# Routing weights applied on token partitions in the two feed-forward stages of an eight-core Flamingo block

## The chip, the cores and the metric

The kernel runs on the 8 cores of one Trainium2 chip. Every core gets all inputs and computes the same code for its own 128 of the 1024 tokens; nothing is exchanged. The metric is the device time of the slowest core in microseconds. The profile is of one execution, on the slowest core. Engines: PE is TensorE (matrix products; PEld are its weight loads), DVE is VectorE, ACT is ScalarE, POOL is GpSimd, SP issues the DMAs.

## The reference

Four residual steps run one after the other. The first and third are attentions over 6404 context rows and are not touched. The other two are mixtures of experts:

```python
# first feed-forward, T tokens, E=64 experts of F=64, D=128
shared = silu(xf @ Ws_up) @ Ws_down
aff = xf @ centroids.T
_, idx = top_k(aff + expert_biases, 8)
w = sigmoid(take_along_axis(aff, idx, axis=1))
w = w / (sum(w, -1, keepdims=True) + 1e-8)
cw = zeros((T, E)).at[arange(T)[:, None], idx].add(w)
h = silu(einsum('td,edf->etf', xf, W_up))
routed = einsum('etd,te->td', einsum('etf,efd->etd', h, W_down), cw)
x = x + tanh(g_ffn[0]) * (shared + routed)      # xf = layernorm(x)

# second feed-forward, E=8 experts of F=512
cw = softmax(x @ w_router) * softmax(x @ w_gating / 0.1)
cw = cw / (sum(cw, -1, keepdims=True) + 1e-9)
h = silu(einsum('bsh,ehf->ebsf', x, w_gate)) * einsum('bsh,ehf->ebsf', x, w_up)
out = einsum('ebsh,bse->bsh', einsum('ebsf,efh->ebsh', h, w_down), cw)
```

## The kernel before

`build` runs five parts in order: prologue, slot attention (to about 478 us), `first_ffn`, `cross_attention` (about 509 to 844 us), `second_ffn`. Each part is a block: five engine programs that meet at its end, so a part starts when the one ahead is done on all engines. Within a block the order on each engine is the order of the program, and semaphores written out by hand tie the engines together.

Both feed-forward parts begin with `OwnNorm` (L963 on): VectorE takes statistics of the 128 token rows (L980, L981), ScalarE a root, VectorE scales the rows (`n_rows`, L985), TensorE transposes them (L992), ScalarE copies the result to `xo_t` (L1000), features on partitions, tokens along the free dimension. Meanwhile TensorE runs nine idle products on zeros (`keep_awake`, L61). After the transpose it multiplies by the centroids (L1164) or the router matrix (L1219) and gets the scores with tokens on the partitions. From these VectorE works out the routing weights, in the first part by L1180 (bias), L1181 to L1183 (the eight best as a mask), L1185 to L1187 (sigmoid times mask), L1188 to L1192 (normalized, into `weigh`); in the second by L1236 to L1249.

`Experts` then does the experts in chunks of 128 inner columns, taken in groups of up to four. The first part has 33 chunks (two experts of 64 in each, the last holds the shared expert) in 9 groups; the second has 32 chunks in 8 groups, one group for each expert. The method `tensor` holds three steps a group:
- `up` (L1057): for each chunk a product with the weights as the stationary operand, so that the inner columns come out on the partitions and the tokens along the free dimension; two products a chunk in the second part (gate and up).
- `spread` (L1065, L1066): since a routing weight belongs to a token and an expert, it has to be brought to the same layout. `weigh` is transposed (L1082), split into an FP16 high and low part (L1108 on ScalarE, L1118 on VectorE), and multiplied by a 0/1 selection mask `pick`, which repeats the weights of a chunk over the partitions. That is two FP16 products a chunk in the first part and two an expert in the second.
- `down` (L1072): for each chunk a product with `h` as the stationary operand, all chunks summed in one PSUM bank.

ScalarE applies Silu to each group (`inner`, L1113), VectorE multiplies in the second part by the other half (L1123), then by the spread weights (`h`, L1132), and at the end adds the bank, times the tanh of the gate, to `x` (L1134). TensorE's order is down(g), up(g + ahead), spread(g + 2), with up four groups ahead in the first part and two in the second. GpSimd writes the masks at the start of each part (`gpsimd`: memsets L1031 to L1039, affine selects L1046). An FP32 product of 128 columns is two PE instructions in the trace. SP loads the weights of the second part (6 MB) while the first part runs (L1154).

Of the kernel before, what the change touches and what calls it, by code (L numbers as in the profile page):

```python
# [14 lines left out]
P = 128  # L15
D = 128
# [946 lines left out]
class OwnNorm:  # L963
# [30 lines left out]
    def scalar(self, act, bank):  # L994
# [3 lines left out]
        act.preload_act_table(ACT.Exp)  # L998
        act.wait_ge(self.turned, self.use)
        act.activation(self.k.xo_t[:, :], self.k.ps[:, bank, 0:TO], ACT.Copy).then_inc(self.ready, 1)  # L1000


class Experts:

    UP, UP2, PICK, Y, CW_BANK = 0, 2, 4, 6, 7

    AHEAD = {True: 2, False: 4}  # L1010

    def __init__(self, k, scope, tag, w, loaded, npick, gate):
        self.k, self.w, self.loaded, self.gate, self.tag = k, w, loaded, gate, tag
        self.nch, self.nw = w.shape[1], w.shape[2] // P
        self.gated = self.nw == 3
        self.ahead = self.AHEAD[self.gated]
        self.groups = [range(c, min(c + GT, self.nch)) for c in range(0, self.nch, GT)]
        self.pick = k.sb(f"{tag}_pick", [P, npick, P], FP16, scope)
        self.pick_parts = [(0, npick)] if self.gated else [(0, self.ahead * GT), (self.ahead * GT, npick)]
        self.weigh = k.sb(f"{tag}_weigh", [P, P], FP32, scope)  # L1020
        self.cw = k.sb(f"{tag}_cw", [P, 2, TO], FP16, scope)
        self.inner = k.sb(f"{tag}_inner", [P, 2, 512], FP32, scope)
        self.gated_in = k.sb(f"{tag}_gated", [P, 2, 512], FP32, scope) if self.gated else self.inner
        self.h = k.sb(f"{tag}_h", [P, 2, 512], FP32, scope)
        self.weigh_zero, self.weigh_ready, self.pick_zero, self.pick_ready, self.cw_turned, self.cw_hi, self.cw_ready = (
            k.sem(f"{tag}_{n}") for n in ("weigh_zero", "weigh_ready", "pick_zero", "pick_ready", "cw_turned", "cw_hi", "cw_ready"))
        self.up_ready, self.spread, self.in_ready, self.g_ready, self.h_ready, self.down_done = (
            k.sem(f"{tag}_{n}") for n in ("up", "spread", "in", "g", "h", "down"))

    def gpsimd(self, pool):  # L1030
        pool.memset(self.weigh[:, :], 0.0).then_inc(self.weigh_zero, 1)  # L1031
        if not self.gated:

            pool.wait_ge(self.weigh_zero, 1)
            pool.memset(self.weigh[:, E0:E0 + 1], 1.0).then_inc(self.weigh_zero, 1)

        for n, (lo, hi) in enumerate(self.pick_parts):
            pick = self.pick[:, lo:hi, :]
            pool.memset(pick, 0.0).then_inc(self.pick_zero, 1)  # L1039
            pool.wait_ge(self.pick_zero, n + 1)  # L1040
            if self.gated:
                base, pattern, view = 0, [[-1, E1], [0, P]], pick
            else:
                per = P // F0
                base, pattern, view = -per * lo, [[-per, hi - lo], [-1, per], [0, F0]], pick.rearrange("p c (e f) -> p c e f", e=per)
            pool.affine_select(out=view, in_=view, compare_op=ALU.not_equal, fill=1.0, base=base, pattern=pattern,  # L1046
                               channel_multiplier=1).then_inc(self.pick_ready, 1)

    def tensor(self, pe, norm):
        k, ps, w, nw, groups = self.k, self.k.ps, self.w, self.nw, self.groups  # L1050

        def up(g):
            if g >= self.ahead:
                pe.wait_ge(self.h_ready, g - self.ahead + 1)
            for s, c in enumerate(groups[g]):
                for m in range(nw - 1):
                    ins = pe.matmul(ps[:, (self.UP, self.UP2)[m] + g % self.ahead, tile(s)], w[:, c, tile(m)], k.xo_t[:, :],  # L1057
                                    start=True, stop=True)
            ins.then_inc(self.up_ready, 1)

        def spread(g):

            for s, at in enumerate([g] if self.gated else groups[g]):
                o = ps[:, self.PICK + g % 2, tile(s)]
                pe.matmul(o, self.pick[:, at, :], self.cw[:, 0, :], start=True, stop=False)  # L1065
                ins = pe.matmul(o, self.pick[:, at, :], self.cw[:, 1, :], start=False, stop=True)  # L1066
            ins.then_inc(self.spread, 1)

        def down(g):
            pe.wait_ge(self.h_ready, g + 1)  # L1070
            for s, c in enumerate(groups[g]):
                ins = pe.matmul(ps[:, self.Y, 0:D], self.h[:, g % 2, tile(s)], w[:, c, tile(nw - 1)], start=c == 0,  # L1072
                                stop=c == self.nch - 1)
            ins.then_inc(self.down_done, 1)

        pe.wait_ge(norm.ready, norm.use)
        pe.wait_ge(self.loaded, 16)
        before = self.before_routing()
        for g in range(before):
            up(g)  # L1080
        pe.wait_ge(self.weigh_ready, 1)
        pe.transpose(ps[:, self.CW_BANK, 0:TO], self.weigh[:, :], k.ident[:, :]).then_inc(self.cw_turned, 1)  # L1082
        for g in range(before, self.ahead):
            up(g)
        pe.wait_ge(self.cw_ready, 1)
        pe.wait_ge(self.pick_ready, 1)
        spread(0)
        spread(1)
        for g in range(len(groups)):
            down(g)  # L1090
            if g + self.ahead < len(groups):
                up(g + self.ahead)
            if g + 2 < len(groups):
                if not self.gated and g + 2 == self.ahead:
                    pe.wait_ge(self.pick_ready, 2)
                spread(g + 2)

    def before_routing(self):

        return self.ahead // 2 if self.gated else self.ahead  # L1100

    def scalar(self, act):
        k, ps = self.k, self.k.ps
        act.preload_act_table(ACT.Silu)
        for g, cs in enumerate(self.groups):
            if g == (1 if self.gated else 2):
                act.wait_ge(self.cw_turned, 1)
                act.activation(self.cw[:, 0, :], ps[:, self.CW_BANK, 0:TO], ACT.Copy).then_inc(self.cw_hi, 1)  # L1108
            n = len(cs) * P
# [3 lines left out]
            act.activation(self.inner[:, g % 2, 0:n], ps[:, self.UP + g % self.ahead, 0:n], ACT.Silu).then_inc(self.in_ready, 1)  # L1113

    def vector(self, dve):
        k, ps = self.k, self.k.ps
        dve.wait_ge(self.cw_hi, 1)
        dve.tensor_tensor(self.cw[:, 1, :], ps[:, self.CW_BANK, 0:TO], self.cw[:, 0, :], ALU.subtract).then_inc(self.cw_ready, 1)  # L1118
        for g, cs in enumerate(self.groups):
            n, b = len(cs) * P, g % 2  # L1120
            dve.wait_ge(self.in_ready, g + 1)
            if self.gated:
                dve.tensor_tensor(self.gated_in[:, b, 0:n], self.inner[:, b, 0:n], ps[:, self.UP2 + g % self.ahead, 0:n],  # L1123
                                  ALU.mult).then_inc(self.g_ready, 1)
                dve.wait_ge(self.g_ready, g + 1)
            dve.wait_ge(self.spread, g + 1)
            if g >= 2:
                dve.wait_ge(self.down_done, g - 1)
            h, inner = (m[:, b, 0:n].rearrange("p (c n) -> p c n", n=P) for m in (self.h, self.gated_in))
            weights = (ps[:, self.PICK + b, 0:P].unsqueeze(1).to_broadcast([P, len(cs), P]) if self.gated else  # L1130
                       ps[:, self.PICK + b, 0:n].rearrange("p (c n) -> p c n", n=P))
            dve.tensor_tensor(h, inner, weights, ALU.mult).then_inc(self.h_ready, 1)  # L1132
        dve.wait_ge(self.down_done, len(self.groups))
        return dve.scalar_tensor_tensor(out=k.x[:, 0, :], in0=ps[:, self.Y, 0:D], scalar=k.tg[:, self.gate:self.gate + 1],  # L1134
                                        in1=k.x[:, 0, :], op0=ALU.mult, op1=ALU.add)


def first_ffn(k, scope, a):
# [4 lines left out]
    x = Experts(k, scope, "f0", k.w0, k.ld_w0, CH0, 1)  # L1143
# [457 lines left out]
```

## Time and profile before

| | us |
|---|---|
| median of 3 runs | 879.63 |
| lowest and highest of them | 877.94, 980.79 |
| profiled execution | 877.76 |
| its span, first to last instruction, slowest core | 876.0 |
| spans of the eight cores | 873.1 to 876.0 |
| busy: PE, DVE, ACT, POOL | 823.1, 607.1, 489.0, 472.7 |
| granted TensorE clock, mean, slowest core | 0.992 of full speed |

The page of the profile gives sums over the whole span; the two feed-forward parts are about 30 us each of it, at 478.9 to 508.6 and 844.1 to 874.0. What limits them is read from the timelines of the engines in those stretches. A timeline row has the start in us, the time from the first start to the last end of so many merged instructions, and in brackets the idle time of the engine ahead of it and what released it. Matmuls overlap, so the spacing of two rows, not their durations, gives what an instruction costs TensorE.

### The profile page before, as it was taken

The page shows a single profiled execution, that of the slowest core. Times are in us where ns is not written, and L with a number is a line of the kernel's source. Part 1 is how long each engine was busy: PE and PEld are TensorE (multiplying, and loading weights), DVE is VectorE, ACT ScalarE, POOL GpSimd, SP SyncE. Part 2 cuts the span into 40 slices and gives each one's busy share as a digit, 9 for nine tenths or more (in the row PEclk, how much of TensorE's full clock was granted, in tenths as well). Part 3 has the DMA queues.
Part 4 walks back from the last instruction along what each step waited for, and adds up shares of the span by engine and source line. Part 5 has one row for each costly group of instructions (what it writes and reads, how often), then busy time and mean ns, then how long its engine had stood idle before and what let it go on. Part 6 is the DMA issues. An engine that isn't in the chain of part 4 may idle for free. (4 is left out here: it accounts for less than half of the span.)

```text
span 876.0 us, 16987 instructions; the slowest of 8 cores (873.1 to 876.0 us)
## 1 busy us (share of the span) xinstructions
PE 823.1 (94%) x6264; PEld 497.4 (57%) x6264; DVE 607.1 (69%) x1300; ACT 489.0 (56%) x1006; POOL 472.7 (54%) x587
## 2 busy tenths in 40 slices
PE   3689999999999999999998889999999999999988
PEld 1456766764567667644454867655444444444458
DVE  6769999984999999759996459685666376421144
ACT  4766666666566666569997244434433433444441
POOL 3337777751577777418886206545445545555620
PEclk9899999999999999999999899999999999999999
DMA  7900000000000000000000700000000000000000
GB/s 206 285 12 2 2 1 3 1 2 1 1 1 2 2 2 2 1 0 1 1 1 33 257 1 3 1 1 1 1 1 0 1 1 1 1 1 0 1 1 4
DMA packets 11266, 18.39 MB, mean 21 GB/s; under 512 B 944, under 2 KB 10672, under 8 KB 10800
## 3 DMA queue, kind: packets, MB, share of 16 engines
q1 hardware_dynamic: 11184, 17.32, 6.7%
q8 instruction: 49, 0.80, 0.4%
q14 instruction: 33, 0.27, 0.1%
HBM read 17.25 MB, written 0.07 MB: 20 GB/s over the span
## 5 line engine op out<-in xcount | busy, mean ns | idle before, releaser
L1479 POOL TENSOR_TENSOR x_exps_lo<-x_exps 128x512 f16<-128x512 f32 (+2 forms) x204 | 171.0, 841 | 180.3 <-ACT x_exps L1463 140.7
L1463 ACT ACTIVATE x_exps<-ps 128x512 f32<-128x512 f32 (+2 forms) x255 | 130.2, 512 | 181.0 <-PE ps L1396 180.5
L876 POOL TENSOR_TENSOR slot_exps_lo<-slot_exps 128x832 f16<-128x832 f32 (+1 forms) x102 | 157.9, 1548 | 81.2 <-ACT slot_exps L784 81.2
L896 DVE TENSOR_REDUCE slot_mx<-ps 128x1 f32<-128x1024 f32 x153 | 186.0, 1216 | 12.8 <-PE ps L660 12.3
L784 ACT ACTIVATE slot_exps<-ps,slot_nb 128x1024 f32<-128x1024 f32 x153 | 169.0, 1104 | 11.7 <-DVE slot_nb L899 10.3
L1501 DVE TENSOR_REDUCE run_max<-ps 128x1 f32<-128x512 f32 (+1 forms) x208 | 130.5, 666 | 51.8 <-PE ps L1369 49.7
L658 PE MATMUL ps<-slot_qh,ctx_rms_t_hi 128*128 128x512 f16 x306 | 116.2, 380 | 3.8 <-ACT slot_exps L784 3.1
L790 ACT ACTIVATE slot_vh<-ctx_rows,slot_rec 128x129 f16<-128x129 f32 x153 | 61.5, 402 | 103.5 <-DVE slot_rec L907 103.5
L659 PE MATMUL ps<-slot_ql,ctx_rms_t_hi 128*128 128x512 f16 x306 | 116.0, 379 | 0.0
L660 PE MATMUL ps<-slot_qh,ctx_rms_t_lo 128*128 128x512 f16 x306 | 116.0, 379 | 0.0
L913 DVE TENSOR_TENSOR slot_exps_lo<-slot_exps 128x192 f16<-128x192 f32 (+1 forms) x102 | 98.1, 961 | 0.0
L1492 DVE TENSOR_TENSOR x_exps_lo<-x_exps 128x512 f16<-128x512 f32 (+1 forms) x51 | 33.3, 653 | 83.8 <-PE ps L1408 73.0
L1405 PE MATMUL ps<-x_exps,ctx_ln_rows 128*128 128x512 bf16 (+2 forms) x255 | 87.5, 343 | 0.0
L1406 PE MATMUL ps<-x_exps,ctx_ln_rows 128*128 128x512 bf16 (+2 forms) x255 | 87.2, 342 | 0.0
L1396 PE MATMUL ps<-q_shifted_hi,ctx_ln_t 128*128 128x512 f16 (+2 forms) x255 | 85.7, 336 | 0.0
L1408 PE MATMUL ps<-x_exps_lo,ctx_ln_rows 128*128 128x512 f16 (+2 forms) x255 | 85.3, 335 | 0.2 <-POOL x_exps_lo L1479 0.2
L1395 PE MATMUL ps<-q_shifted_lo,ctx_ln_t 128*128 128x512 f16 (+2 forms) x255 | 85.5, 336 | 0.0
L1394 PE MATMUL ps<-q_shifted_hi,ctx_ln_t 128*128 128x512 f16 (+2 forms) x255 | 85.3, 335 | 0.1
L672 PE MATMUL ps<-slot_vl,slot_exps 128*128 128x129 f16 x867 | 75.1, 221 | 6.2 <-POOL slot_vl L869 1.0
L668 PE MATMUL ps<-slot_vh,slot_exps 128*128 128x129 f16 x867 | 74.4, 221 | 0.1
L679 PE MATMUL ps<-slot_vh,slot_exps_lo 128*128 128x129 f16 x867 | 74.4, 221 | 0.0
L1369 PE MATMUL ps<-ctx_ln_t,q_hi 128*128 128x512 f16 (+1 forms) x208 | 69.3, 372 | 1.0 <-ACT q_hi L1442 0.5
(241 smaller groups left out, 1261.7 us busy)
## 6 DMA issues: line engine op xcount, KB each, us to landing
ffn_w<-in_ffn_w SPq DMA_DIRECT2D x1, 6144.0 KB, 21.9
ffn_w<-in_ffn_w SPq DMA_DIRECT2D x1, 4224.0 KB, 21.4
ctx_rows<-in_ctx SPq DMA_DIRECT2D x1, 1024.0 KB, 12.1
ctx_rows<-in_ctx SPq DMA_DIRECT2D x1, 896.0 KB, 10.1
ctx_rows<-in_ctx SPq DMA_DIRECT2D x1, 768.0 KB, 7.8
slot_w<-in_slot_w SPq DMA_DIRECT2D x1, 576.0 KB, 9.0
x_rows<-in_x SPq DMA_DIRECT2D x1, 512.0 KB, 6.7
ctx_rows<-in_ctx SPq DMA_DIRECT2D x1, 512.0 KB, 8.2
```

The lines of the kernel that those rows point to most:

```text
L658: pe.matmul(o, k.pth[:, tile(j)], qh[:, half(h)], start=True, stop=False)
L659: pe.matmul(o, k.pth[:, tile(j)], ql[:, half(h)], start=False, stop=False)
L660: ins = pe.matmul(o, k.ptl[:, tile(j)], qh[:, half(h)], start=False, stop=True)
L784: act.activation(e[:, j % R, :].rearrange("p (h n) -> p h n", h=2), ps[:, b:b + 2, :], ACT.Exp, bias=nb[:, j % R, :], accum_out=sums[:, j ...
L876: pool.tensor_tensor(el[:, q, at], e[:, q, at], top(e[:, q, at]), ALU.subtract).then_inc(el_ready, 1)
L896: m_chain(dve.tensor_reduce(mx[:, q, :], ps[:, b:b + 2, :], AX.XY, ALU.max))
L913: dve.tensor_tensor(el[:, q, at], e[:, q, at], top(e[:, q, at]), ALU.subtract)
L1405: pe.matmul(o, k.n_rows[:, j, 0, :], eh, start=j == 0, stop=False)
L1406: pe.matmul(o, k.n_rows[:, j, 1, :], eh, start=False, stop=False)
L1463: act.activation(e[:, u % R, 0:w], ps[:, u % NSB, 0:w], ACT.Exp).then_inc(exp_done, 1)
L1479: pool.tensor_tensor(el[:, q, 0:w], e[:, q, 0:w], top(e[:, q, 0:w]), ALU.subtract).then_inc(pool_low, 1)
L1501: dve.tensor_reduce(runmax[:, h, g:g + 1], ps[:, bank(use), 0:keys], AX.X, ALU.max).then_inc(side_free, 1)
```

## The change

`Experts` is replaced by `FirstExperts` and `SecondExperts`. The masks, the transpose and the split of the weights, and the spread products are gone in both.

In the first part `up` makes `xo_t` the stationary operand and takes the weights of up to four chunks as one moving operand of 512 columns, so that tokens lie on the partitions. Silu follows as before. VectorE multiplies each expert's 64 columns by the token's weight, which is broadcast along the free dimension from `cw` in SBUF. The result `h` is transposed, one PE transpose a chunk (`turn`), and copied to SBUF by ScalarE (`ht`); `down` uses `ht`. TensorE's order is turn(g), down(g - 1), up(g + 4). The weights are not normalized before use: `cw` holds mask times (tanh(score/2) + 1), twice the sigmoid, and for the shared expert the sum of these plus 2e-8; the reciprocal of that sum times the gate is applied once at the end. ScalarE loads the Silu table in the norm where it loaded Exp, and uses Tanh in place of Exp.

In the second part `up` and `down` keep their layout, but `up` does the four gate products first and signals them, then the four others. Each expert's down products go to a bank of their own (two in turn), and VectorE adds the bank, times the expert's weight (with the gate multiplied in), to `x`, eight times. GpSimd has no program there. The output DMA waits for the eighth addition.

The diff, cut to its core:

```diff
-class Experts:
+class FirstExperts:
+    UP, TURN, Y = 0, 4, 6
+    AHEAD = 4
+    def up(self, pe, g):
+        if g >= self.AHEAD:
+            pe.wait_ge(self.in_ready, g - self.AHEAD + 1)
+        cs = self.groups[g]
+        out = self.k.ps[:, self.UP + g % self.AHEAD, self.cols(g)].rearrange("p (c n) -> p c n", n=P)
+        pe.matmul(out, self.k.xo_t[:, :], self.k.w0[:, cs[0]:cs[-1] + 1, 0:P], start=True, stop=True).then_inc(self.up_ready, 1)
+    def turn(self, pe, g):
+        pe.wait_ge(self.h_ready, g + 1)
+        if g >= 2:
+            pe.wait_ge(self.ht_ready, g - 1)
+        for s, _ in enumerate(self.groups[g]):
+            ins = pe.transpose(self.k.ps[:, self.TURN + g % 2, tile(s)], self.h[:, g % 2, tile(s)], self.k.ident[:, :])
+        ins.then_inc(self.turned, 1)
+    def down(self, pe, g):
+        pe.wait_ge(self.ht_ready, g + 1)
+        for s, c in enumerate(self.groups[g]):
+            ins = pe.matmul(self.k.ps[:, self.Y, 0:D], self.ht[:, g % 2, tile(s)], self.k.w0[:, c, P:2 * P],
+                            start=c == 0, stop=c == CH0 - 1)
+        ins.then_inc(self.down_done, 1)
+    def tensor(self, pe):
+        n = len(self.groups)
+        for g in range(self.AHEAD):
+            self.up(pe, g)
+        for g in range(n + 1):
+            if g < n:
+                self.turn(pe, g)
+            if g >= 1:
+                self.down(pe, g - 1)
+            if g + self.AHEAD < n:
+                self.up(pe, g + self.AHEAD)
+    def scalar(self, act):
...
+        def turned(g):
+            act.wait_ge(self.turned, g + 1)
+            if g >= 2:
+                act.wait_ge(self.down_done, g - 1)
+            act.activation(self.ht[:, g % 2, self.cols(g)], ps[:, self.TURN + g % 2, self.cols(g)], ACT.Copy).then_inc(self.ht_ready, 1)
+        inner(0)
+        for g in range(n):
+            if g + 1 < n:
+                inner(g + 1)
+            turned(g)
+    def vector(self, dve):
...
+            weights = self.cw[:, per * cs[0]:per * (cs[-1] + 1)].unsqueeze(2).to_broadcast([P, per * len(cs), F0])
             dve.tensor_tensor(h, inner, weights, ALU.mult).then_inc(self.h_ready, 1)
         dve.wait_ge(self.down_done, len(self.groups))
 # first_ffn
-            x.gpsimd(pool)
+            pool.memset(x.cw[:, E0:E0 + 2], 0.0).then_inc(zero, 1)
-            norm.scalar(act, NORM_BANK)
+            norm.scalar(act, NORM_BANK, ACT.Silu)
-            act.activation(sig[:, :], aff, ACT.Exp, scale=-1.0).then_inc(e_ready, 1)
+            act.activation(sig[:, :], aff, ACT.Tanh, scale=0.5).then_inc(e_ready, 1)
-            chain(dve.tensor_scalar(sig[:, :], sig[:, :], 1.0, None, ALU.add))
-            chain(dve.reciprocal(sig[:, :], sig[:, :]))
-            chain(dve.tensor_tensor(sig[:, :], sig[:, :], rest[:, :], ALU.mult))
-            chain(dve.tensor_reduce(total[:, 0:1], sig[:, :], AX.X, ALU.add))
-            chain(dve.tensor_scalar(total[:, 0:1], total[:, 0:1], 1e-8, None, ALU.add))
-            chain(dve.reciprocal(total[:, 1:2], total[:, 0:1]))
-            dve.wait_ge(x.weigh_zero, 2)
-            dve.tensor_scalar(x.weigh[:, 0:E0], sig[:, :], total[:, 1:2], None, ALU.mult).then_inc(x.weigh_ready, 1)
+            chain(dve.scalar_tensor_tensor(out=x.cw[:, 0:E0], in0=sig[:, :], scalar=1.0, in1=rest[:, :], op0=ALU.add, op1=ALU.mult))
+            chain(dve.tensor_reduce(total[:, 0:1], x.cw[:, 0:E0], AX.X, ALU.add))
+            dve.wait_ge(zero, 1)
+            chain(dve.tensor_scalar(x.cw[:, E0:E0 + 1], total[:, 0:1], 2e-8, None, ALU.add))
             x.vector(dve)
+            chain(dve.reciprocal(total[:, 0:1], x.cw[:, E0:E0 + 1]))
+            chain(dve.tensor_tensor(total[:, 1:2], total[:, 0:1], k.tg[:, 1:2], ALU.mult))
+            dve.scalar_tensor_tensor(out=k.x[:, 0, :], in0=ps[:, x.Y, 0:D], scalar=total[:, 1:2], in1=k.x[:, 0, :],
+                                     op0=ALU.mult, op1=ALU.add)
+class SecondExperts:
+    GATE, UP, Y = 0, 2, 4
+    def up(self, pe, e):
...
+        for m, bank in enumerate((self.GATE, self.UP)):
+            for s in range(CPE):
+                ins = pe.matmul(k.ps[:, bank + e % 2, tile(s)], k.w1[:, CPE * e + s, tile(m)], k.xo_t[:, :], start=True, stop=True)
+            ins.then_inc(self.up_ready, 1)
+    def tensor(self, pe):
+        self.up(pe, 0)
+        self.up(pe, 1)
+        for e in range(E1):
+            self.down(pe, e)
+            if e + 2 < E1:
+                self.up(pe, e + 2)
+    def vector(self, dve):
...
+        def summed(e):
+            dve.wait_ge(self.down_done, e + 1)
+            if e:
+                dve.wait_ge(self.summed, e)
+            else:
+                dve.wait_ge(self.cw_ready, 1)
+            return dve.scalar_tensor_tensor(out=k.x[:, 0, :], in0=k.ps[:, self.Y + e % 2, 0:D], scalar=self.cw[:, e:e + 1],
+                                            in1=k.x[:, 0, :], op0=ALU.mult, op1=ALU.add).then_inc(self.summed, 1)
+        product(0)
+        for e in range(E1):
+            if e + 1 < E1:
+                product(e + 1)
+            summed(e)
 # second_ffn
-            x.gpsimd(pool)
+            act.preload_act_table(ACT.Silu)
-            dve.tensor_scalar(x.weigh[:, 0:E1], prod[:, :], cs[:, 1:2], None, ALU.mult).then_inc(x.weigh_ready, 1)
-            x.vector(dve).then_inc(done, 1)
+            dve.tensor_scalar(x.cw[:, :], prod[:, :], cs[:, 1:2], k.tg[:, 3:4], ALU.mult, ALU.mult).then_inc(x.cw_ready, 1)
+            x.vector(dve)
-            sp.wait_ge(done, 1)
+            sp.wait_ge(x.summed, E1)
```

## Rows read from the trace of the kernel before

**Rows 1.** Timeline, TensorE, first feed-forward stage: start us, us, engine, line, operation, count

```profile
481.79 0.43 PE L1164 MATMUL ps<-centroids_t,x_own_t 128*128 128x64 f32 x2 [0.37 <-ACT x_own_t L1000]
...
482.06 3.79 PE L1057 MATMUL ps<-x_own_t,ffn_w 128*128 128x128 f32 x32
...
498.24 1.11 PE L1072 MATMUL ps<-ffn_w,f_h 128*128 128x128 f32 x8
...
499.18 1.06 PE L1057 MATMUL ps<-x_own_t,ffn_w 128*128 128x128 f32 x8
...
500.52 1.11 PE L1072 MATMUL ps<-ffn_w,f_h 128*128 128x128 f32 x8
...
506.88 1.33 PE L1072 MATMUL ps<-ffn_w,f_h 128*128 128x128 f32 x10
```

**Rows 2.** Busy time in stretches, same stage; last three columns: granted clock, DMA share, GB/s

```profile
485.85:488.60 2.75, 0.00 (x1) 0.00 (x1) 2.56 (x5) 0.00 (x0) 1.70 (x1) 1.00 1.36 450
...
489.20:495.90 6.70, 6.28 (x40) 5.95 (x41) 1.67 (x3) 1.24 (x3) 0.00 (x0) 0.50 0.98 333
```

**Rows 3.** Timeline, VectorE, same stage

```profile
480.27 0.77 DVE L985 TENSOR_SCALAR n_rows<-x_rows,n_sc 128x128 f32<-128x128 f32 x1
...
482.26 0.23 DVE L1180 TENSOR_TENSOR top_biased<-ps,expert_bias 128x64 f32<-128x64 f32 x1 [1.22 <-PE ps L1164]
...
483.37 1.80 DVE L1185 TENSOR_SCALAR top_sig<-top_sig 128x64 f32<-128x64 f32 x1
...
485.79 1.82 DVE L1187 TENSOR_TENSOR top_sig<-top_sig,top_rest 128x64 f32<-128x64 f32 x1
...
487.65 0.22 DVE L1188 TENSOR_REDUCE top_total<-top_sig 128x1 f32<-128x64 f32 x1
...
508.25 0.35 DVE L1134 SCALAR_TENSOR_TENSOR x_rows<-ps,tanh_gates,x_rows 128x128 f32<-128x128 f32 x1 [0.83 <-PE ps L1072]
```

**Rows 4.** Timeline, GpSimd, same stage: its last instruction

```profile
485.27 2.28 POOL L1046 TENSOR_SCALAR_AFFINE_SELECT f_pick<-f_pick 128x2176 f16<-128x2176 f16 x1
```

**Rows 5.** Timeline, TensorE, second feed-forward stage

```profile
847.42 2.03 PE L1057 MATMUL ps<-x_own_t,ffn_w 128*128 128x128 f32 x16
...
856.97 1.95 PE L1057 MATMUL ps<-x_own_t,ffn_w 128*128 128x128 f32 x16
...
872.43 1.16 PE L1072 MATMUL ps<-ffn_w,f_h 128*128 128x128 f32 x8 [1.07 <-DVE f_h L1132]
```

**Rows 6.** Timeline, VectorE, second feed-forward stage

```profile
845.40 1.03 DVE L985 TENSOR_SCALAR n_rows<-x_rows,n_sc 128x128 f32<-128x128 f32 x1
...
849.77 0.23 DVE L1249 TENSOR_SCALAR f_weigh<-soft_prod,soft_cs 128x8 f32<-128x8 f32 x1
...
871.69 0.69 DVE L1132 TENSOR_TENSOR f_h<-f_gated,ps 128x512 f32<-128x512 f32 x1
...
873.63 0.35 DVE L1134 SCALAR_TENSOR_TENSOR x_rows<-ps,tanh_gates,x_rows 128x128 f32<-128x128 f32 x1 [1.25 <-PE ps L1072]
```

**Rows 7.** Timeline, VectorE, start of the cross attention

```profile
510.24 0.35 DVE L985 TENSOR_SCALAR n_rows<-x_rows,n_sc 128x128 f32<-128x128 f32 x1
```

**Rows 8.** Timeline, TensorE, start of the cross attention

```profile
511.48 0.49 PE L1355 MATMUL ps<-x_own_t,wqk_heads 128*128 128x128 f32 x2 [0.37 <-ACT x_own_t L1000]
```

**Rows 9.** Timeline, TensorE, slot attention's update: transposes, then 512 wide FP32 products

```profile
202.53 1.09 PE L741 MATMUL ps<-ident,slot_exps 128*128 128x128 f32 x8 [0.61 <-ACT slot_exps L822]
...
203.46 1.02 PE L700 MATMUL ps<-slots_t,slot_w 128*128 128x512 f32 x2
...
204.32 1.88 PE L700 MATMUL ps<-slot_exps_lo,slot_wvi 128*128 128x512 f32 x4
```

**Rows 10.** Timeline, ScalarE, first feed-forward stage

```profile
484.06 1.08 ACT L1113 ACTIVATE f_inner<-ps 128x512 f32<-128x512 f32 x2
```

**Rows 11.** Timeline, ScalarE, second feed-forward stage

```profile
848.36 1.28 ACT L1104 ACT_TABLE_LOAD   x1
```

**Rows 12.** L424, prologue transposes: TensorE and weight load busy, granted clock, DMA, GB/s

```profile
38.00:39.00 1.00, 1.00 (x9) 1.00 (x8) 0.72 1.10 406
```

More of the change, by code:

```diff
@@ L992, in tensor, with scalar @@
         pe.transpose(self.k.ps[:, bank, 0:TO], self.xn[:, :], self.k.ident[:, :]).then_inc(self.turned, 1)
-    def scalar(self, act, bank):
+    def scalar(self, act, bank, after=ACT.Exp):
         act.wait_ge(self.d_ch, self.CHAINED * (self.use - 1) + 2)
         act.activation(self.root[:, :], self.mv[:, 1:2], ACT.Sqrt, bias=self.k.eps5[:, :]).then_inc(self.root_ready, 1)
-        act.preload_act_table(ACT.Exp)
+        act.preload_act_table(after)
         act.wait_ge(self.turned, self.use)
@@ L1000, in scalar @@
         act.activation(self.k.xo_t[:, :], self.k.ps[:, bank, 0:TO], ACT.Copy).then_inc(self.ready, 1)
-class Experts:
[L1008 to L1100, printed above, removed]
-    def scalar(self, act):
[L1103 to L1109, printed above, removed]
@@ new lines, with __init__, cols, inner @@
+class FirstExperts:
+    UP, TURN, Y = 0, 4, 6
+    AHEAD = 4
+    def __init__(self, k, scope):
+        self.k = k
+        self.groups = [range(c, min(c + GT, CH0)) for c in range(0, CH0, GT)]
+        self.cw = k.sb("f0_cw", [P, E0 + 2], FP32, scope)
+        self.inner, self.h, self.ht = (k.sb(f"f0_{n}", [P, 2, 512], FP32, scope) for n in ("inner", "h", "h_t"))
+        self.up_ready, self.in_ready, self.h_ready, self.turned, self.ht_ready, self.down_done, self.cw_ready = (
+            k.sem(f"f0_{n}") for n in ("up", "in", "h", "turned", "ht", "down", "cw"))
+    def cols(self, g):
+        return slice(0, len(self.groups[g]) * P)
+    def up(self, pe, g):
[28 more added lines that the diff above has]
+                self.up(pe, g + self.AHEAD)
+    def scalar(self, act):
+        ps, n = self.k.ps, len(self.groups)
+        def inner(g):
@@ L1127, in vector @@
             if g >= 2:
[L1128 to L1131, printed above, removed]
+                dve.wait_ge(self.turned, g - 1)
+            per = P // F0
+            h, inner = (m[:, g % 2, self.cols(g)].rearrange("p (e f) -> p e f", f=F0) for m in (self.h, self.inner))
@@ L1146, in first_ffn @@
     total = k.sb("top_total", [P, 2], FP32, scope)
[L1147 removed]
+    aff_ready, e_ready, zero, d_ch = (k.sem(f"top_{n}") for n in ("aff", "exp", "zero", "dve"))
     NORM_BANK, AFF_BANK = 6, 7
@@ L1205, in second_ffn @@
     cs = k.sb("soft_cs", [P, 2], FP32, scope)
-    lg_ready, x_ready, e_ready, d_ch, done, out_done = (k.sem(f"soft_{n}") for n in ("lg", "x", "exp", "dve", "done", "out"))
+    lg_ready, x_ready, e_ready, d_ch, out_done = (k.sem(f"soft_{n}") for n in ("lg", "x", "exp", "dve", "out"))
     NORM_BANK, LOGIT_BANK = 6, 7
```

59 lines of the change are left out of this document (38 added, 21 removed).

## The prediction, made before the changed kernel ran

> **What bounds the kernel now.** I read the page first for the place of the two feed-forward stages, then the chain that ended last, then the timeline of each engine in both stages, and last the busy time in stretches with the granted clock. Each stage is a short serial head (norm, routing weights) followed by a loop in which TensorE never rests. The first one updates x at 508.25 [rows 3], the second at 873.63 [rows 6], and everything after a stage waits for that update, so a microsecond taken from either stage leaves the total. The reader should see three things.
>
> First, the head of the first stage. VectorE's step L1185 on 64 columns takes 1.80 us and L1187 1.82, while L1180 on as many takes 0.23 [rows 3]; L1187 ends at 487.61, and GpSimd's mask instruction, which began earlier, at 487.55 [rows 4]. The mask writing holds VectorE up. The norm's L985 shows it as well: 0.77 and 1.03 in the two stages [rows 3, 6], 0.35 where GpSimd is idle [rows 7]. Second, what this costs TensorE: it stands still for 2.75 us (485.85 to 488.60), its granted clock falls from 1.00 to 0.50, so from 2.4 to 1.2 GHz, and 489.20 to 495.90 runs at half speed with TensorE nearly always busy [rows 2]. Third, the loops. One group of the first costs TensorE 2.28 us from down product to down product (498.24 to 500.52): 0.94 down (to 499.18), 0.89 up, and the remaining 0.45 for the eight spread products [rows 1]. The 0.89 is the difference between sixteen up instructions (1.95) and eight (1.06) [rows 5, 1], so 0.111 each.
>
> **First stage, part by part.**
> *Head.* The masks and the weight memsets go; GpSimd keeps one memset of two columns. L985 then takes 0.35, and the time from its start to the first TensorE product should be that of the third norm, 511.48 - 510.24 = 1.24 [rows 7, 8], with 0.27 more to the first up product (482.06 - 481.79) [rows 1]: 1.51 in place of 1.79. The ups start at 481.78, 0.28 earlier. An up group becomes one product of 512 columns, two instructions of 0.43 (from 203.46 to 204.32 there are two) [rows 9]: 0.86. Four take 3.44, and TensorE is at the first turn at 485.22.
> *Routing on VectorE.* L1180 moves to 481.98; as now, 1.11 later (482.26 to 483.37) the not_equal is done [rows 3]; then come the fused add and multiply (no row has this form; 0.23 as L1180 and not 1.82, since GpSimd is idle by then), the sum at 0.22 and a one-column add at no more, 0.71 with hand-overs. The first h starts at 483.80 and takes 0.69, as a 512 wide product does [rows 6]. The broadcast weights lie in SBUF where a PSUM tile was read; I keep 0.69, and up to 0.7 more would be covered, as h(0) is ready at 484.5 and wanted at 485.22. If this cover were gone, each further microsecond would be one of TensorE's. ScalarE's two Silu take 1.08 [rows 10], follow the ups, and are earlier than this. So the 2.75 us pause is gone, and with it the fall of the clock.
> *Loop.* Turn: eight transposes take 203.46 - 202.53 = 0.93, so 0.116 each [rows 9]; 33 of them 3.84. Down: 0.94 for four pairs, 0.235 each [rows 1]; 33 are 7.76. Ups four to seven 4 x 0.86, the last single one 0.22: 3.66. Sum 15.26, TensorE through at 500.48. The spreads (0.45 a group) and the transposes (0.46) cancel; the loop gains 0.03 a group by the wide ups and, at its start, the half-speed stretch and the pause.
> *Who may be late.* New on the way from h to down are a transpose and a ScalarE copy. ScalarE does a Silu and a copy a group, about 1.1 to 1.2 us, against 2.26 of TensorE with an up in the group and 1.40 in the last four. The ring copy, Silu, h, turn, copy spans two groups: 0.60 + 0.60 + 0.69 + 0.46 and 0.19 for the result to land, with four hand-overs of 0.05, is 2.74, so 1.37 a group: just hidden. An up waits for the Silu four groups back, a turn's bank for the copy two back; both are past.
> *Tail.* Now the last down group starts at 506.88, issues five pairs until 508.06, and the update starts 0.19 later, at 508.25 [rows 1, 3]. After: 500.48 + 0.19, then the reciprocal and the product with the gate on one column, now behind the last down. The bounds of these two are nothing and the 0.22 of a 64 wide step each; I take the upper, 0.45 with hand-over. The update starts at 501.12: **7.1 us less** (508.25 - 501.12 = 7.13). The weights of the second stage are still loaded then, as now, and no instruction before 844 reads them.
>
> **Second stage.**
> *Head.* The ups start at 845.40 + 1.51 = 846.91, not 847.42 [rows 5, 6]. The transpose of the weights, its copies and the wait for them go. Both up groups run through, 2 x 1.78: 850.47. VectorE's weights are ready at 850.00 - 0.51 = 849.49 [rows 6]. The Silu table load, at 848.36 for 1.28 [rows 11], moves to 847.85; Silu ends at 849.73, the product (0.69) at 850.42. The first down starts at 850.5.
> *Loop.* Eight downs of 0.94 and six ups of 1.78 (0.11 of spreads a group gone): 7.52 + 10.68 = 18.20, so 868.7. VectorE does a product (0.69) and an update (0.35) in 2.72 us; its load is no bound.
> *Tail.* Now the last down waits 1.07 us for Silu and two products [rows 5]. After, the gate half is finished first, Silu overlaps the other half, and one product follows: 0.19 + 0.69 + 0.05 = 0.93 against the 0.94 of the down before, so nothing. From the end of issue (872.43 + 0.94) to the update it is 0.26 now [rows 5, 6]: 868.96. **4.7 us less** (873.63 - 868.96). Only the last of eight updates is behind it, at the 0.35 of today's.
>
> **Sum.** 7.13 + 4.67 = 11.8. The profiled execution took 877.76 us (span 876.0), so 865.96, in figures 866.0. The median of the runs shown is 879.63 and their lowest 877.94; the gain is 1.3% of either. About 2% is what a measurement of this kernel can tell from no change, so the likely verdict is no difference, though the mean moves.
>
> **A rule against the change.** In the prologue a stretch of 1.00 us in which TensorE did transposes alone had a mean granted clock of 0.72, on its way from 0.50 to 1.00 [rows 12]: the clock rose during transposes. The Trainium skill (TensorE: Matmul & The Clock Gate, Part 4: PE-mode transpose) says that they do not count as busy and that the full clock doesn't engage for them. By that the loop could lose its clock, and its rival is priced below.
>
> **The rivals.**
> *A. The clock falls once more* (at the start, where TensorE has no work between the keep-awake products and the first up, or by light load): another 6.7 us at half speed [rows 2] cost 3.35: 869.3. For it: one fall in the stage now. Against: the only pauses left are under half a microsecond.
> *B. ScalarE or VectorE is late.* If hand-overs took 0.2 in place of 0.05, the ring would be 1.67 a group, 0.27 too much in four groups: 867.1. If Tanh needed another table than Silu, two loads of 1.28 would put h(0) about 1.2 us behind TensorE: 867.2. Both: 868.3.
> *C. Slower: the transposes cost the first loop its clock.* At half speed throughout, its 15.26 us of work take 15.26 more: 881.2. It decides once more than 11.8 us of that work run at 1.2 GHz. For it: the rule above. Against: rows 12, and three quarters of the loop are ordinary products.
> *D. The gain stays away* (same time as before, 877.8): the waits only move. Against: both stages end on TensorE, and the sum removes its pauses, not an average.
>
> **How the numbers follow.** Forecast 0.80 (alone 864.5 to 868), A 0.07, B 0.08, C 0.03, D 0.01, and 0.01 that more is found. The low end of 863.5 takes the two one-column steps of the tail at nothing (0.45), the downs at an up pair's 0.222 (65 of them, 0.013 less each, 0.85) and a microsecond for unlike executions; the high end of 870.0 is A (869.3) with the rest of that microsecond. C, D and part of the mixtures stay out. Over 2% faster (under 862.0) needs 5.8 us more than the sum: 0.03 with unlike executions. Over 2% slower (over 897) no case reaches: 0.02.
>
> **What would show it.** Right: L985 at 0.35 in all norms; the step behind not_equal at 0.23; no pause of TensorE over 0.5 us from first up to last down, clock 1.00 throughout; groups of 2.26 and then 1.40; 1.07 us of wait gone before the last down. Wrong: granted clock 0.50 in the first loop (A, C); TensorE waiting for the copy or h in the last four groups, or a second table load (B); L985 still over 0.7, which would put the hold-up elsewhere than at GpSimd.

## The result, and the profile after

The changed kernel takes 867.4 us (median of ten runs, lowest 864.8). Some executions of both kernels had disturbed cores; among undisturbed ones the ratio of after to before is **0.9855, 95% interval 0.9837 to 0.9873**. That is 1.45% less, 12.7 us of 877.76. It is under the 2% by which I stated the chances, but eight times the half width of the interval (0.18%): a gain that the measurement tells clearly.

The profiled execution took 869.7 us, its slowest core 868.0. The head of its page (busy time, then the rows of 40 slices):

```profile
span 868.0 us, 16801 instructions; the slowest of 8 cores (857.9 to 868.0 us)
...
PE 818.6 (94%) x6165; PEld 490.4 (56%) x6165; DVE 598.4 (69%) x1295; ACT 491.5 (57%) x1012; POOL 462.5 (53%) x579
...
PEclk9799999999999999999999999999999999999999
```

This span is only 8.0 us shorter than the 876.0 of before, and the page doesn't say why. The prologue and the slot attention are unchanged in the code, yet the first feed-forward stage starts at 483.54 on this core and at 473.46 on core 1, whose span is 857.9. Slice 2 of the clock row is a 7: from 25 to 50 us, in the prologue, this core's mean granted clock was 0.78. Before, the stage started between 476.4 and 478.9 on the eight cores. So the difference of two profiled spans mixes in when the prologue's clock came up. Counted from the stage's first instruction (VectorE's L980) the cores of the changed kernel agree to 0.1 us, and seven of the eight of the kernel before to 0.3. I compare that way from here on:

| us, on the cores of one execution | before | after | less |
|---|---|---|---|
| first stage, its L980 to that of the cross attention | 29.8 to 30.0 (one core 28.6) | 22.22 | 7.7 |
| cross attention, L980 to L980 | 335.1 | 335.1 | 0 |
| second stage, L980 to the last update of x | 29.57 | 24.80 | 4.77 |
| first stage's L980 to the end | 396.8 to 397.1 (one core 395.6) | 384.44 to 384.55 | 12.5 |

The one shorter core of the kernel before is core 3. There the clock was at 0.50 from 488.33 to 491.76, 3.4 us, where it was 6.7 on the core of [rows 2], and the stage is 28.62 in place of 30.00.

TensorE in the first stage behind the norm, timeline as in [rows 1]:

```profile
486.12 0.43 PE L1113 MATMUL ps<-centroids_t,x_own_t 128*128 128x64 f32 x2 [0.37 <-ACT x_own_t L1000]
486.39 3.65 PE L1025 MATMUL ps<-ffn_w,x_own_t 128*128 128x512 f32 x8
489.88 0.60 PE L1032 MATMUL ps<-ident,f_h 128*128 128x128 f32 x4
...
493.37 0.60 PE L1032 MATMUL ps<-ident,f_h 128*128 128x128 f32 x4
493.81 1.06 PE L1038 MATMUL ps<-ffn_w,f_h_t 128*128 128x128 f32 x8
494.70 1.02 PE L1025 MATMUL ps<-ffn_w,x_own_t 128*128 128x512 f32 x2
495.56 0.60 PE L1032 MATMUL ps<-ident,f_h 128*128 128x128 f32 x4
...
500.64 0.60 PE L1032 MATMUL ps<-ident,f_h 128*128 128x128 f32 x4
...
501.97 0.60 PE L1032 MATMUL ps<-ident,f_h 128*128 128x128 f32 x4
...
503.41 1.28 PE L1038 MATMUL ps<-ffn_w,f_h_t 128*128 128x128 f32 x10
```

After the 0.37 for ScalarE's copy, also in [rows 1], no row has an idle time in brackets: the pause of [rows 2] is gone. Turn to turn is 2.19 (493.37 to 495.56), then 1.33 where no up is left (500.64 to 501.97). The clock over the whole stretch (busy time in stretches, columns as in [rows 2]):

```profile
486.39:505.00 18.61, 18.30 (x119) 14.03 (x118) 7.55 (x19) 10.67 (x20) 0.00 (x0) 1.00 0.72 297
```

VectorE in the same stage, against [rows 3], and ScalarE up to its first Silu:

```profile
484.92 0.35 DVE L985 TENSOR_SCALAR n_rows<-x_rows,n_sc 128x128 f32<-128x128 f32 x1
...
487.69 0.22 DVE L1137 SCALAR_TENSOR_TENSOR f_cw<-top_sig,top_rest 128x64 f32<-128x64 f32 x1
...
488.39 1.29 DVE L1083 TENSOR_TENSOR f_h<-f_inner,f_cw 128x512 f32<-128x512 f32 x2
...
504.72 0.16 DVE L1143 RECIPROCAL top_total<-f_cw 128x1 f32<-128x1 f32 x1 [2.36 <-PE ps L1038]
...
505.11 0.35 DVE L1145 SCALAR_TENSOR_TENSOR x_rows<-ps,top_total,x_rows 128x128 f32<-128x128 f32 x1
```

```profile
484.40 1.28 ACT L998 ACT_TABLE_LOAD   x1
...
486.85 0.22 ACT L1122 ACTIVATE top_sig<-ps 128x64 f32<-128x64 f32 x1 [0.78 <-DVE top_biased L1131]
487.51 0.60 ACT L1061 ACTIVATE f_inner<-ps 128x512 f32<-128x512 f32 x1 [0.43 <-PE ps L1025]
```

L985 is 0.35, not 0.77; the step that makes the weights takes 0.22 where L1187 took 1.82; and one table load serves Tanh and Silu. From L985 to the update is 20.19 (484.92 to 505.11), where it was 27.98 (480.27 to 508.25, [rows 3]).

The second stage, TensorE, against [rows 5], and VectorE's last update:

```profile
847.34 1.10 PE L1176 MATMUL ps<-ffn_w,f_h 128*128 128x128 f32 x8
848.28 1.95 PE L1167 MATMUL ps<-x_own_t,ffn_w 128*128 128x128 f32 x16
850.06 1.06 PE L1176 MATMUL ps<-ffn_w,f_h 128*128 128x128 f32 x8
...
863.46 2.16 PE L1176 MATMUL ps<-ffn_w,f_h 128*128 128x128 f32 x16
```

```profile
865.66 0.35 DVE L1211 SCALAR_TENSOR_TENSOR x_rows<-ps,f_cw,x_rows 128x128 f32<-128x128 f32 x1 [0.75 <-PE ps L1176]
```

The two last downs now stand in one row of sixteen instructions; the 1.07 of [rows 5] is gone. A group is 2.68 (847.34 is the first, a little longer; 850.06 - 847.34 = 2.72, then 2.68 each).

### The profile page after: what moved, and what is told of

The parts are those of the page before. It is cut to its first block and busy times, and to the rows that moved or that the text cites. A ratio compares the mean times of both kernels' runs of the same rounds, so it can differ in the third digit from the quotient of the medians.

```text
span 868.0 us, 16801 instructions; the slowest of 8 cores (857.9 to 868.0 us)
## 1 busy us (share of the span) xinstructions
PE 818.6 (94%) x6165; PEld 490.4 (56%) x6165; DVE 598.4 (69%) x1295; ACT 491.5 (57%) x1012; POOL 462.5 (53%) x579
## 5 line engine op out<-in xcount | busy, mean ns | idle before, releaser
L784 ACT ACTIVATE slot_exps<-ps,slot_nb 128x1024 f32<-128x1024 f32 x153 | 168.8, 1103 | 11.8 <-DVE slot_nb L899 10.3
```

The costliest lines, as they stand in the source:

```text
L784: act.activation(e[:, j % R, :].rearrange("p (h n) -> p h n", h=2), ps[:, b:b + 2, :], ACT.Exp, bias=nb[:, j % R, :], accum_out=sums[:, j ...
```

## The experiments

The theory to be tested was the prediction's. In the first stage GpSimd's mask writing holds VectorE, which keeps TensorE idle, which costs it its clock; the new layout removes that and the spread products. In the second stage the spreads, the pause for the weights, and the wait ahead of the last down go. Its rivals: the clock loss is the main part by itself; the masks alone explain the gain, and the new layout adds little; or the masks don't matter, and the layout does it all. "Stages" below are those of the table above.

**The first stage alone.** The changed first stage with the second stage of before:

```diff
 # changed kernel
-class SecondExperts:
+class Experts:            # with GpSimd's masks, weigh, spread, as before
 # second_ffn as before
```

> Only the first feed-forward stage is the changed one, the second is as before. My theory (each stage's gain stands by itself, since nothing else waits on it): from the norm's scaling (L985) to the update of x the first stage takes 20.2 us as in the changed kernel, the second 28.2 as before; 7.8 us less than before in all, ratio 0.991. Rival (the gain of one stage needs the other, or is partly given back in the cross attention behind it): less than 6 us.

Ratio 0.9923 (0.9900 to 0.9945). In the trace the first stage is 22.22, as in the changed kernel, and the second 29.57, as before; from the stage's start 389.2. The two gains add up: 7.7 from the kernel before to this one, 4.8 from this one to the changed kernel. Nothing is given back between them: the cross attention is 335.1 in all three.

**Masks of one or two tiles in the kernel before.** GpSimd has next to nothing to write, all products remain:

```diff
-        self.pick_parts = [(0, npick)] if self.gated else [(0, self.ahead * GT), (self.ahead * GT, npick)]
+        self.pick_parts = [(0, 1)] if self.gated else [(0, 1), (1, 2)]
+        self.nmask = 1 if self.gated else 2
...
-                pe.matmul(o, self.pick[:, at, :], self.cw[:, 0, :], start=True, stop=False)
-                ins = pe.matmul(o, self.pick[:, at, :], self.cw[:, 1, :], start=False, stop=True)
+                pe.matmul(o, self.pick[:, at % self.nmask, :], self.cw[:, 0, :], start=True, stop=False)
+                ins = pe.matmul(o, self.pick[:, at % self.nmask, :], self.cw[:, 1, :], start=False, stop=True)
```

> The kernel before, but GpSimd writes only 2 of the 33 selection masks of the first stage and 1 of the 8 of the second, and the spread products use these for all chunks, so that the weights reach the wrong experts; all TensorE, VectorE and ScalarE instructions stay. My theory (GpSimd's mask writing holds up VectorE, that delays TensorE, and the pause costs the clock): L985 0.35, L1185 and L1187 0.23, TensorE's pause in the head falls from 2.75 to under 1 us, granted clock 1.00 throughout the stage; 6 to 6.5 us less in the first stage, 0.5 in the second, so over half of the change's gain without its new layout; ratio 0.992. Rival (the layout and the spared spread products are the gain): less than 2 us.

There is no ratio for this run, nor for the three further down that give none. Their stages are read from the trace of one execution, in which the eight cores agree to 0.02 us on the length of each feed-forward stage. First stage 24.20, second 29.02, from the first stage's start 390.7: 6.3 less than before, of which 5.7 are in the first stage (a little under the 6 to 6.5 that I expected) and 0.55 in the second. The granted clock is 1.00 from 478.70 to 503.00. Its timeline of VectorE, then of TensorE:

```profile
482.86 0.20 DVE L1186 TENSOR_SCALAR top_sig<-top_sig 128x64 f32<-128x64 f32 x1
...
483.67 0.22 DVE L1188 TENSOR_TENSOR top_sig<-top_sig,top_rest 128x64 f32<-128x64 f32 x1
```

```profile
485.18 0.27 PE L1083 MATMUL ps<-ident,f_weigh 128*128 128x128 f32 x1
486.15 0.23 PE L1066 MATMUL ps<-f_cw,f_pick 128*128 128x128 f16 x1 [0.70 <-DVE f_cw L1119]
...
487.62 1.16 PE L1073 MATMUL ps<-ffn_w,f_h 128*128 128x128 f32 x8 [0.40 <-DVE f_h L1133]
```

The two steps on 64 columns (L1185 and L1187 in [rows 3]) fall from 1.80 and 1.82 to 0.20 and 0.22. The transpose of the weights follows the ups with no wait. So it was GpSimd's mask writing that held VectorE up, shown in the kernel of before itself. What is left between this kernel and the changed one, 2.0 in the first stage and 4.2 in the second, is the rest of the change. In the first stage it is the transpose of the weights with the waits of 0.70 and 0.40 just seen, and 0.1 a group, less the 0.39 that the changed kernel pays for its tail; the spread products themselves (0.45 a group) are replaced by transposes that cost as much (0.44). In the second stage the first down comes 2.05 earlier (7.19 us behind L985 here, 5.14 in the changed kernel); the rest is 0.16 a group and the wait of 1.07 ahead of the last down.

**The clock by itself.** Twelve of the idle products fill TensorE's pause in the kernel before; masks and order stay:

```diff
         for g in range(before):
             up(g)
+        if not self.gated:
+            keep_awake(k, pe, self.PICK, 12)
         pe.wait_ge(self.weigh_ready, 1)
```

> The kernel before with 12 idle products on zeros put ahead of TensorE's wait for the routing weights in the first stage (2.6 of its 2.75 us of pause). The pause is filled, not taken away. My theory (6.7 us at half clock follow from the pause): clock 1.00 through the stage, 3.2 us less, ratio 0.9963. Rival (the clock falls there for another reason, or its price lies beside other work): same time.

Ratio 0.9980 (0.9966 to 0.9993); first stage 27.48, so 2.5 less instead of 3.2. The stretches that ran at 0.50 in [rows 2], and TensorE's first down:

```profile
485.00:490.50 5.50, 4.29 (x32) 2.24 (x30) 3.81 (x9) 0.28 (x1) 2.00 (x1) 1.00 1.13 386
490.50:498.00 7.50, 7.45 (x77) 7.42 (x78) 2.25 (x4) 2.39 (x4) 0.00 (x0) 1.00 0.90 323
```

```profile
485.14 2.75 PE L61 MATMUL ps<-zero_h 128*128 128x512 f16 x12
488.05 0.33 PE L1084 MATMUL ps<-ident,f_weigh 128*128 128x128 f32 x1 [0.16 <-DVE f_weigh L1194]
...
490.55 1.16 PE L1072 MATMUL ps<-ffn_w,f_h 128*128 128x128 f32 x8 [0.41 <-DVE f_h L1134]
```

The clock is granted in full throughout, and 0.41 of wait for VectorE's h appears: part of the half-speed time had lain beside VectorE's product, where a faster TensorE gains nothing. The fall of the clock was worth 2.5 of the first stage's 7.7; it is a consequence, and not the main cost.

**The masks back in the changed kernel**, unused, with GpSimd instructions of the same kinds and sizes:

```diff
+def mask_work(pool, tiles, parts, sem):
+    for n, c in enumerate(parts):
+        m = tiles[:, 0:c, :]
+        pool.memset(m, 0.0).then_inc(sem, 1)
+        pool.wait_ge(sem, 2 * n + 1)
+        pool.affine_select(out=m, in_=m, compare_op=ALU.not_equal, fill=1.0, base=0, pattern=[[-1, c], [0, P]],
+                           channel_multiplier=1).then_inc(sem, 1)
+        pool.wait_ge(sem, 2 * n + 2)
...
             pool.memset(x.cw[:, E0:E0 + 2], 0.0).then_inc(zero, 1)
+            mask_work(pool, masks, (16, 17), mask_sem)
 # second_ffn, gpsimd
+            mask_work(pool, masks, (8,), mask_sem)
```

> The changed kernel with GpSimd's mask writing put back in both stages (same sizes, into tiles that nobody reads). Theory 1 (every VectorE instruction with two SBUF inputs is held up by any GpSimd instruction): the first h waits for the last mask, 8.7 us behind the start of the stage and not 4.9, TensorE pauses about 3 us and its clock falls: 6 us or more lost in the first stage, 0.5 in the second. Theory 2 (only GpSimd instructions that read SBUF, the affine selects, hold up such an instruction; a memset holds up a one-input FP32 instruction only): the first two h slip in while the second memset runs, TensorE never waits for them, and only the norm's 0.28 and 0.5 are lost: 0.8 us in all.

Ratio 0.9869 (0.9851 to 0.9886). First stage 22.27 (0.05 more), second 25.52 (0.72 more). The total is the 0.8 of Theory 2, its parts are not: it had 0.28 in the first stage and 0.5 in the second. The masks cost 6.3 us in the old layout and 0.8 in the new one. So either cure alone brings much of the 12.5: sparing the masks 6.3, the rest of the change with the masks kept 11.7. The two overlap, and what one part is worth depends on whether the other is there. VectorE's and GpSimd's timelines (core 0) show why:

```profile
475.42 0.51 DVE L985 TENSOR_SCALAR n_rows<-x_rows,n_sc 128x128 f32<-128x128 f32 x1
...
478.25 0.23 DVE L1149 SCALAR_TENSOR_TENSOR f_cw<-top_sig,top_rest 128x64 f32<-128x64 f32 x1
...
478.95 1.29 DVE L1083 TENSOR_TENSOR f_h<-f_inner,f_cw 128x512 f32<-128x512 f32 x2
...
832.56 1.02 DVE L984 SCALAR_TENSOR_TENSOR n_sc<-n_mv,n_sc 128x1 f32<-128x1 f32 x1
```

```profile
474.05 1.80 POOL L1090 MEMSET masks<- 128x2048 f16 x1
...
476.00 2.00 POOL L1092 TENSOR_SCALAR_AFFINE_SELECT masks<-masks 128x2048 f16<-128x2048 f16 x1
478.06 1.91 POOL L1090 MEMSET masks<- 128x2176 f16 x1
...
832.48 1.09 POOL L1092 TENSOR_SCALAR_AFFINE_SELECT masks<-masks 128x1024 f16<-128x1024 f16 x1
```

L985, with one SBUF tile as input, took 0.51 and ended 0.08 behind the memset (475.93 and 475.85). L1149 and most of the first h, with two SBUF inputs, ran at full speed beside the memset from 478.06; L984, a single column with two, took 1.02 and ended with the affine select (833.58 and 833.57). The Trainium skill (SBUF — State Buffer, section SBUF: two separate sides) says that both engines share one pair of ports, locked for a whole instruction, and that a VectorE instruction with two SBUF inputs takes it only against a GpSimd instruction that reads SBUF; the trace agrees in L1149, the first h and L984. The new order has no step with one SBUF input on 64 columns like L1185 in its routing, and its fused step falls beside a memset. The second of these is timing: L1149 began at 478.25, only 0.25 behind the end of the first affine select (478.00), and no run moves the two against each other.

**Do transposes keep the clock?** In the changed kernel, with the output on its way, TensorE rests 9.89 us and then does nothing but transposes:

```diff
 # second_ffn, gpsimd: four memsets behind the output DMA, then
             x.tensor(pe)
+            pe.wait_ge(idle_sem, 4)
+            for n in range(90):
+                pe.transpose(ps[:, 7, tile(n % 4)], x.h[:, 0, tile(n % 4)], k.ident[:, :])
```

> The changed kernel, and when its output has landed TensorE pauses while GpSimd writes a tile four times (about 8 us), then makes 90 transposes of 128x128 FP32 into a bank that nobody reads. Only the granted clock during these is of interest, not the time. Theory (transposes count as work for the clock, as a row of the prologue suggested): the clock, fallen to 0.50 in the pause, comes back to 1.00 within them and their spacing goes from 0.22 to 0.11 us. Rival (they don't count): 0.50 and 0.22 us to the end, 20 us.

TensorE's timeline, then the stretches (clock third from the end):

```profile
873.35 11.78 PE L1253 MATMUL ps<-ident,f_h 128*128 128x128 f32 x90 [9.89 <-POOL idle_tile L1241]
```

```profile
874.00:875.00 1.00, 1.00 (x7) 1.00 (x6) 0.00 (x0) 0.00 (x0) 0.00 (x0) 0.50 0.07 16
876.00:877.00 1.00, 1.00 (x7) 1.00 (x6) 0.00 (x0) 0.00 (x0) 0.00 (x0) 0.52 0.00 0
877.00:878.00 1.00, 1.00 (x12) 1.00 (x11) 0.00 (x0) 0.00 (x0) 0.00 (x0) 1.00 0.00 0
```

They begin at half clock, and the clock comes back to 1.00 at 877 with no other product in between. (The counts take in instructions that only reach into a stretch.) Rival C's mechanism is refuted, not just absent here: the rule of the Trainium skill that it came from (TensorE: Matmul & The Clock Gate, Part 4: PE-mode transpose) doesn't hold for these FP32 transposes on this chip; the measurement decides. Transposes of other types were not run.

**Why the second stage's downs are cheaper.** I had taken 0.94 a down from the old loop. In the new one, two FP16 products on zeros are put ahead of each down, as the spreads were:

```diff
+        for _ in range(2):
+            pe.matmul(k.ps[:, 7, 0:P], k.zero_h[:, 0:P], k.zero_h[:, 0:P], start=True, stop=True)
         for s in range(CPE):
             ins = pe.matmul(k.ps[:, self.Y + e % 2, 0:D], self.h[:, e % 2, tile(s)], ...
```

> The changed kernel with two FP16 products of 128 columns (zeros, into a bank that nobody reads) ahead of each down group of the second stage, where the kernel before had its two spread products. Theory (an FP32 product behind an FP16 one waits for its weight load, which is longer than an FP16 product): four down pairs take 0.94 us and not 0.89, a group 2.84 and not 2.68; 1.3 us more in the stage, of which only 0.9 is the products' own. Rival (down products are slower before because of what they read): 0.89 a down group, 0.9 us more in all.

```profile
846.45 0.28 PE L1176 MATMUL ps<-zero_h 128*128 128x128 f16 x2
846.56 1.11 PE L1178 MATMUL ps<-ffn_w,f_h 128*128 128x128 f32 x8
847.51 1.95 PE L1167 MATMUL ps<-x_own_t,ffn_w 128*128 128x128 f32 x16
849.30 0.28 PE L1176 MATMUL ps<-zero_h 128*128 128x128 f16 x2
```

In this timeline the down is back at 0.95 (846.56 to 847.51) and a group at 2.85 in place of 2.68: 0.11 for the products and 0.05 to 0.06 for the FP32 down behind them. The stage is 25.87, 1.07 more, not 1.3. The first down pays only the 0.11 of its products, as it takes 0.94 in the changed kernel too (847.34 to 848.28). The last down pays next to nothing: from the start of the last but one to the update of x it is 2.21 here and 2.20 in the changed kernel, so its products lie in a wait for h. The per-group price was right, the count of groups on the path not.

**The order within an up group.** Gate and up products alternate again and are signalled together:

```diff
-        for m, bank in enumerate((self.GATE, self.UP)):
-            for s in range(CPE):
+        for s in range(CPE):
+            for m, bank in enumerate((self.GATE, self.UP)):
                 ins = pe.matmul(...)
-            ins.then_inc(self.up_ready, 1)
+        ins.then_inc(self.up_ready, 1)
```

> The changed kernel with gate and up products of the second stage chunk by chunk in turn, as before, and one signal behind both. Theory (gate first hides the Silu and so the tail only): the groups stay at 2.68 us, but the last down waits 0.19 + 0.60 + 0.69 and hand-overs behind the last up, 1.5 us against the 0.89 of the down ahead of it: 0.6 us more, and the first down starts about 0.6 later too unless the routing chain sets it; 0.6 to 1.2 in all. Rival (ScalarE's Silu is never late): no change.

TensorE's last down (core 0):

```profile
860.64 1.16 PE L1176 MATMUL ps<-ffn_w,f_h 128*128 128x128 f32 x8 [0.52 <-DVE f_h L1203]
```

The stage is 25.37, 0.57 more, the low end of what I expected: the first down starts no later. Groups stay at 2.68; nearly all of it is a wait of 0.52 ahead of the last down, half of the 1.07 in [rows 5].

**A faster version.** The two one-column steps of the tail move behind the second h, and the idle products of each norm go from nine to eight:

```diff
-    AWAKE = 9
+    AWAKE = 8
 # FirstExperts.vector(dve, ready)
             dve.tensor_tensor(h, inner, weights, ALU.mult).then_inc(self.h_ready, 1)
+            if g == 1:
+                ready()
 # first_ffn
-            x.vector(dve)
-            chain(dve.reciprocal(total[:, 0:1], x.cw[:, E0:E0 + 1]))
-            chain(dve.tensor_tensor(total[:, 1:2], total[:, 0:1], k.tg[:, 1:2], ALU.mult))
+            def scale():
+                chain(dve.reciprocal(total[:, 0:1], x.cw[:, E0:E0 + 1]))
+                chain(dve.tensor_tensor(total[:, 1:2], total[:, 0:1], k.tg[:, 1:2], ALU.mult))
+            x.vector(dve, scale)
```

> The changed kernel with two edits: the reciprocal and the product with the gate of the first stage are done behind the second h, when VectorE is idle, and not behind the last down product; and each norm has 8 idle products in place of 9, as TensorE otherwise is through with them 0.2 us after the rows are ready. Theory (both lie on the path): from the start of the first feed-forward stage to the end 384.46 us becomes 383.5 (0.39 from the first edit, 3 x 0.19 from the second). Rival (8 idle products are too few, or the rows come later than I read): 0.4 us only.

Ratio 0.9848 (0.9818 to 0.9877); from the stage's start 383.8 to 384.0, so 0.6 less than the changed kernel, about six tenths of what I expected. VectorE, behind its last wait for TensorE (core 0):

```profile
498.99 0.35 DVE L1149 SCALAR_TENSOR_TENSOR x_rows<-ps,top_total,x_rows 128x128 f32<-128x128 f32 x1 [2.36 <-PE ps L1038]
499.74 0.29 DVE L980 BATCH_NORM_STATS2 n_st<-x_rows 128x6 f32<-128x128 f32 x1 [0.40 <-PEq L1102]
```

The norm's transpose on TensorE, in this kernel (its stage starts at 477.90) and in the changed one (483.54):

```profile
479.68 0.33 PE L992 MATMUL ps<-ident,n_rows 128*128 128x128 f32 x1
```

```profile
485.48 0.27 PE L992 MATMUL ps<-ident,n_rows 128*128 128x128 f32 x1
```

The two steps' 0.39 (504.72 to 505.11 in the changed kernel) is saved, less the next part's start, 0.40 where it was 0.30. The idle products give 0.1 a norm, not 0.19: with eight the transpose starts 0.16 earlier (1.78 behind the stage's start, not 1.94), right behind the rows, but takes 0.33 where it took 0.27, so that 0.09 is left at the next product. The times alone can't tell this kernel from the changed one (their intervals overlap); that it is 0.6 us better is read from the eight cores' traces.

## Why the prediction was right or wrong

- **The forecast of no difference: wrong.** The step that failed is the sentence that about 2% is what a measurement of this kernel can tell from no change, "so the likely verdict is no difference". The 2% had no row or run behind it. The runs showed a ratio of 0.9855 with an interval of 0.18% to either side. The 11.8 us that I had worked out are 1.3%, over seven times that; the forecast should have been a small, certain gain. The 0.95 that my chances left (0.03 for over 2% faster, 0.02 for over 2% slower) was a chance for "within 2%", and I let it stand for "no difference". The sum beside it is wrong too: 862.0 is 4.0 below my 866.0, not 5.8, which goes with 2% of the profiled 877.76 (860.2). Nothing else hangs on it.
- **The time: right**, 867.4 in the range 863.5 to 870.0. By the ratio the profiled 877.76 becomes 865.0, 1.0 below the forecast; by the traces, 12.5 less, not 11.8.
- **First stage, head: right.** L985 0.35; L985 to the first up 1.47 (forecast 1.51); to the first turn 4.96 (4.95); h(0) begun 3.47 after L985 (3.53), and the single h rows 0.69 each, so that the broadcast weights cost nothing extra; no pause, clock 1.00. The chain from masks to VectorE to pause to clock holds: before_small_masks broke it at its first link and the rest fell too.
- **First stage, loop: two terms too large.** A down pair costs 0.223 (0.89 for four, 493.81 to 494.70), not 0.235, and a transpose 0.110 (0.44 for four), not 0.116. Over 33 of each, 0.4 and 0.2. From first turn to the end of issue it was 14.65 (update at 505.11, less 0.39 for the tail steps and 0.19 to land, less 489.88), not 15.26. The term for the downs was read from a loop in which each stood behind FP16 products; half_products shows that this neighbour costs 0.05. The transposes' came from another part of the kernel [rows 9]. The low end of my range held the first of these, as "an up pair's 0.222".
- **Tail: right in kind**, 0.39 for the two steps (0.45).
- **Second stage: right but for the same term.** Ups, first down and groups came as worked out: 5.14 from L985 to the first down (5.10), 2.68 a group (2.72). The tail is 0.06 longer than forecast (two downs to the update 2.20, forecast 0.94 + 0.94 + 0.26), and 0.16 longer than two downs of 0.89 would make it: "so nothing" for the last down's wait was a shade too good. interleaved shows that the gate-first order is what holds this wait down. 4.77 against 4.67.
- **Rivals.** A: no fall of the clock; and its price, 3.35, looks too high, as before_awake gave 2.5 for such a stretch in the old order. B: one table load, no late engine. C: refuted. D: refuted by the result, and by first_only, where each stage keeps its own gain.

## What to carry to other kernels

Ask of a long GpSimd instruction which VectorE steps it can hold, and whether those are on the path: the same masks cost 6.3 us in one order of work and 0.8 in the other. When a change has two parts, try each without the other before giving either the credit. Price each product from a row where its neighbours are those it will have. Before forecasting "no difference", compare the expected gain with the interval of the measurement, not with a round percentage; and compare traces from the first changed instruction on, as the spans differ by up to 10 us for reasons that lie ahead of it.

## What the runs showed that I had not expected

- An FP32 product behind FP16 ones costs 0.05 more: the same down is 0.95 behind two of them and 0.90 behind FP32 products. The first down of the changed second stage, which follows a short wait and no FP16 product, takes 0.94 as well. Why is open.
- A quarter of a clock loss was free: filling the pause brought 2.5, where 6.70 us at 0.50 had 3.35 to give. The wait of 0.41 for h is half of the difference. Another 0.2 is half of the 0.42 us of these 6.70 in which TensorE stood idle ([rows 2]: busy 6.28), waiting for the weights' low part; a faster clock gives nothing there. The last 0.2 I have not traced.
- Transposes alone brought the granted clock from 0.50 to 1.00.
- The start of the first changed stage varied over 10 us between cores of one execution (473.46 to 483.54) with the clock in the prologue, while all 384 us behind it agreed to 0.1.
